# Scores of two sequences per call on four row groups, and a second spread of v in the other group's banks

## The edit

A call of `qk` now makes the scores of two sequences with eight matmuls of 32 rows and 256 columns, four of them on the four row groups, each group's result in a bank of its own; the four banks are banks 0 and 1 of both groups, whichever group the scores are of. For this the k and q projections write in another layout, in pieces; keys and queries are evicted in another shape, the queries in four instructions instead of two per group; and the laid-out keys of a group are two tiles of 512 columns instead of four. The second spread of v (d = 1) of each group goes into the other group's banks, and two matmuls ahead of the first group's third spread, whose result was not used, are gone. The order of work on all engines is new; some items in it moved between stages.

```diff
-W0_COLS = {"wk": 128, "wv": 128, "bv": 64, "vec": 2 * len(VEC), "bd": KV, "ones": VP, "wq": 512, "wo": 512}
+W0_COLS = {"wk": 128, "wv": 128, "bv": 64, "vec": 2 * len(VEC), "bd": KV // 2, "ones": VP, "wq": 512, "wo": 512}
...
-                         [("kbd", NB * GROUP), ("q2", NB * P), ("prob0", 2 * GROUP), ("prob1", 2 * GROUP),
+                         [("kbd", 2 * GROUP), ("q2", NB * P), ("prob0", 2 * GROUP), ("prob1", 2 * GROUP),
...
+        def spread_bank(i, d):
+
+            return T[1 - i if (i, d) in ((1, 1), (0, 1)) else i]["vrep"]
...
-        def queries(t):
-
-            return t["q2"].rearrange("p (b h t) -> p b h t", b=NB, h=2)
+        def queries(t, hs, h):
+
+            return t["q2"].rearrange("p (k b h t) -> p k b h t", k=2, b=2, h=2)[:, hs, :, h, :]
+
+        def pairs(ap):
+            return ap.rearrange("p (b t) -> p b t", b=2)
+
+        def parity(ap, b):
+
+            return ap.rearrange("p (q b t) -> p q b t", b=2, t=L)[:, :, b, :]
+
+        def score_bank(r):
+            return T[r // 2]["bank"][r % 2]
+
+        def k_bank(i):
+            return T[0]["bank"][0][:, 0:TOK] if i == 0 else T[1]["bank"][2][:, TOK:2 * TOK]
+
+        def q_bank(i, hs):
+            return T[0]["bank"][1 + 2 * hs][:, 0:TOK] if i == 0 else T[1]["bank"][3][:, hs * TOK:(hs + 1) * TOK]
+
+        def kbd_of(t, p):
+            return t["kbd"][:, p * GROUP:(p + 1) * GROUP].rearrange("p (h k s) -> p h k s", h=2, k=KV // 2)
+
+        def k_of(t, p):
+            return t["kT"].rearrange("p (h b s) -> p h b s", h=2, b=2)[:, :, p, :].unsqueeze(2)\
+                .broadcast_to([P, 2, KV // 2, L])
+
+        def own_head():
+            return bdmask.unsqueeze(1).unsqueeze(3).broadcast_to([P, 2, KV // 2, L])
...
                 pe.wait_ge(S["wk_in"], 16)
-                for c in range(2):
-                    for h in range(2):
-                        last = mm(T[i]["bank"][0][64 * h:64 * h + 64, 0:TOK], Wc("wk", c, 0, 64), half(T[i]["c"], c),
-                                  c == 0, c == 1)
+                for hs in range(2):
+                    for c in range(2):
+                        for r in range(4):
+                            last = mm(k_bank(i)[32 * r:32 * r + 32, hs * P:(hs + 1) * P], Wc("wk", c, 32 * hs, 32),
+                                      parity(half(T[i]["c"], c), r // 2), c == 0, c == 1)
                 last.then_inc(S["k_mm"], 1)
 
             def q_proj(i):
+
 
                 pe.wait_ge(D["x_in"][i], 16)
                 pe.wait_ge(S["wq_in"], 16)
-                for h in range(2):
-                    for c in range(2):
-                        last = mm(T[i]["bank"][1 + 2 * h][:, 0:TOK], Wc("wq", c, h * P), half(T[i]["x"], c), c == 0, c == 1)
-                    last.then_inc(S["q_mm"], 1)
+                for hs in range(2):
+                    for h in range(2):
+                        for c in range(2):
+                            for b in range(2):
+                                last = mm(q_bank(i, hs)[64 * b:64 * b + 64, h * P:(h + 1) * P],
+                                          Wc("wq", c, 64 * (2 * hs + h), 64), parity(half(T[i]["x"], c), b), c == 0, c == 1)
+                        last.then_inc(S["q_mm"], 1)
...
-            def qk(i, b):
+            def qk(i, p):
 
 
                 t = T[i]
-                if b == 0:
-                    pe.wait_ge(S["q_ev"], 2 * (i + 1))
+                if p == 0:
+                    pe.wait_ge(S["q_ev"], 4 * (i + 1))
                     pe.wait_ge(S["kbd"], i + 1)
                 else:
-                    pe.wait_ge(S["masked"], 8 * i + 2 * b)
-                    pe.wait_ge(S["kbdg"], (NB - 1) * i + b)
-                for gp in range(2):
-                    rows = slice(64 * gp, 64 * gp + 64)
-                    mm(t["bank"][gp][:, :], t["q2"][rows, b * P:(b + 1) * P], t["kbd"][rows, b * GROUP:(b + 1) * GROUP])\
-                        .then_inc(S["qk_mm"], 1)
+                    pe.wait_ge(S["kbdg"], i + 1)
+                if i or p:
+                    pe.wait_ge(S["masked"], 8 * i + 4 * p)
+                for hs in range(2):
+                    for r in range(4):
+                        rows = slice(32 * r, 32 * r + 32)
+                        q = 2 * hs + p
+                        last = mm(score_bank(r)[:, hs * TOK:(hs + 1) * TOK], t["q2"][rows, q * P:(q + 1) * P],
+                                  t["kbd"][rows, p * GROUP + hs * TOK:p * GROUP + (hs + 1) * TOK])
+                        if hs == 1:
+                            last.then_inc(S["qk_mm"], 1)
...
                 pe.wait_ge(S["xh1"], 2 * i + m + 1)
+                if m == 0:
+                    pe.wait_ge(S["masked"], 14 + 2 * i)
...
                     pe.wait_ge(S["x0"], 2 * (i + 1))
+                    if i == 1:
+                        pe.wait_ge(S["a"], 2)
...
+                elif (i, d) == (1, 1):
+                    pe.wait_ge(S["a"], PAIRS)
+                elif (i, d) == (0, 1):
+                    pe.wait_ge(S["x0"], 4)
                 else:
-                    pe.wait_ge(S["a"], PAIRS * i + d)
-                if (i, d) == (0, 2):
-                    for h in range(2):
-                        mm(T[i]["vrep"][:, h * CM:h * CM + TOK], C["ident"], W["wg"][:, 0:TOK])
+                    pe.wait_ge(S["a"], PAIRS * i + (1 if d == 2 and i in (1, 0) else d))
                 for h in range(2):
                     j = 2 * d + h
                     rows = slice(32 * (j % 4), 32 * (j % 4) + 32)
-                    last = mm(T[i]["vrep"][:, h * CM:(h + 1) * CM], C["sel0" if j < 4 else "sel1"][rows, :],
+                    last = mm(spread_bank(i, d)[:, h * CM:(h + 1) * CM], C["sel0" if j < 4 else "sel1"][rows, :],
...
-                pe.wait_ge(S["a"], PAIRS * (i + 1))
+                pe.wait_ge(S["a"], PAIRS + 2 if i == 0 else 2 * PAIRS)
...
-            warm(0, 5); v_proj(0); k_proj(0); q_proj(0); qk(0, 0); v_proj(1); k_proj(1); qk(0, 1); tr(0, 0, 0)
-            q_proj(1); tr(0, 0, 1); qk(0, 2); pv(0, 0); tr(0, 1, 0); qk(0, 3); tr(0, 1, 1); qk(1, 0)
-            tr(0, 2, 0); pv(0, 1); tr(0, 2, 1); qk(1, 1); tr(0, 3, 0); pv(0, 2); tr(0, 3, 1); tr(1, 0, 0)
-            qk(1, 2); pv(0, 3); tr(1, 0, 1); centerw(0); wo(0, 0); wo(0, 1); tr(1, 1, 0); pv(1, 0); tr(1, 1, 1)
-            qk(1, 3); tr(1, 2, 0); pv(1, 1); tr1(0, 0); tr1(0, 1); tr(1, 2, 1); w1mm(0); tr(1, 3, 0); pv(1, 2)
-            tr(1, 3, 1); w2mm(0, 0); w2mm(0, 1); w2mm(0, 2); w2mm(0, 3); pv(1, 3); w2mm(0, 4); wo(1, 0)
-            wo(1, 1); dec1(0); v1mm(0); k1mm(0); r1mm(0); tr1(1, 0); dec2(0); tr1(1, 1); vrep(0, 0); w1mm(1)
-            vrep(0, 1); w2mm(1, 0); w2mm(1, 1); w2mm(1, 2); gmm(0); vrep(0, 2); w2mm(1, 3); v1mm(1); dec1(1)
-            vrep(0, 3); k1mm(1); r1mm(1); dec2(1); vrep(1, 0); w2mm(1, 4); rukmm(0); vrep(1, 1); wob(0, 1)
-            wob(0, 0); vrep(1, 2); gmm(1); acc(0, 0); acc(0, 1); vrep(1, 3); varg(0, 0); varg(0, 1); rukmm(1)
-            wob(1, 1); wob(1, 0); wo1(0, 0); acc(1, 0); acc(1, 1); tr2(0, 0); varg(1, 0); varg(1, 1); wo1(0, 1)
-            fkmm(0, 0); wo1(1, 0); tr2(0, 1); wo1(1, 1); frmm(0, 0); fvmm(0, 0); tr2(1, 0); frmm(0, 1)
-            tr2(1, 1); fkmm(0, 1); fkmm(1, 0); frmm(1, 0); fvmm(0, 1); fkmm(1, 1); fvmm(1, 0); frmm(1, 1)
-            fvmm(1, 1)
+            warm(0, 5); v_proj(0); k_proj(0); q_proj(0); qk(0, 0); k_proj(1); q_proj(1); tr(0, 0, 0); qk(0, 1)
+            tr(0, 0, 1); v_proj(1); tr(0, 1, 0); pv(0, 0); tr(0, 1, 1); centerw(0); tr(0, 2, 0); qk(1, 0)
+            tr(0, 2, 1); pv(0, 1); tr(0, 3, 0); pv(0, 2); tr(0, 3, 1); tr(1, 0, 0); qk(1, 1); pv(0, 3)
+            tr(1, 0, 1); wo(0, 0); wo(0, 1); tr(1, 1, 0); tr(1, 1, 1); pv(1, 0); tr(1, 2, 0); pv(1, 1)
+            tr1(0, 0); tr1(0, 1); tr(1, 2, 1); w1mm(0); tr(1, 3, 0); pv(1, 2); tr(1, 3, 1); w2mm(0, 0)
+            w2mm(0, 1); w2mm(0, 2); w2mm(0, 3); pv(1, 3); w2mm(0, 4); wo(1, 0); wo(1, 1); dec1(0); v1mm(0)
+            k1mm(0); r1mm(0); dec2(0); vrep(0, 0); vrep(0, 1); tr1(1, 0); tr1(1, 1); gmm(0); w1mm(1); vrep(0, 2)
+            w2mm(1, 0); w2mm(1, 1); w2mm(1, 2); w2mm(1, 3); rukmm(0); w2mm(1, 4); v1mm(1); dec1(1); vrep(0, 3)
+            k1mm(1); r1mm(1); vrep(1, 0); vrep(1, 1); dec2(1); gmm(1); acc(0, 0); vrep(1, 2); wob(0, 0)
+            acc(0, 1); wob(0, 1); varg(0, 0); vrep(1, 3); varg(0, 1); rukmm(1); wob(1, 0); wo1(0, 0); wo1(0, 1)
+            acc(1, 0); acc(1, 1); tr2(0, 0); varg(1, 0); wob(1, 1); tr2(0, 1); varg(1, 1); fkmm(0, 0); wo1(1, 0)
+            frmm(0, 0); wo1(1, 1); fvmm(0, 0); tr2(1, 0); fkmm(0, 1); frmm(0, 1); tr2(1, 1); fvmm(0, 1)
+            fkmm(1, 0); frmm(1, 0); fkmm(1, 1); fvmm(1, 0); frmm(1, 1); fvmm(1, 1)
...
-                v.tensor_scalar(T[i]["kT"], T[i]["bank"][0][:, 0:TOK], V("bk", 0), None, ALU.add).then_inc(S["k_ev"], 1)
-
-            def kbdf(i, b=0):
+                if i == 1:
+                    dve.wait_ge(S["v_mm"], 2)
```

(130 more changed lines are left out.)

18 lines of the change are left out of this document (2 added, 16 removed).

## What the kernel has to compute

```python
# attention: 32 query heads of 8 values, 8 key/value heads
q = hidden @ Wq + bq; k = ctx @ Wk + bk; v = ctx @ Wv + bv
scores = einsum('bkgld,bksd->bkgls', q, k) * scale + mask
attn = softmax(scores)
out = einsum('bkgls,bksd->bkgld', attn, v) @ Wo + bo
x = layer_norm(out + hidden) * gamma + beta
# RWKV time mixing: five mixed inputs, then
w = exp(-exp(time_decay + tanh(x5[1] @ decay_w1) @ decay_w2))
r, k, v, g = x5[3] @ Wr.T, x5[0] @ Wk.T, x5[2] @ Wv.T, silu(x5[4] @ Wg.T)
def step(s, rkvw):                      # per head of 8, over time
    a = k_t[:, :, :, None] * v_t[:, :, None, :]
    out = einsum('bhk,bhkd->bhd', r_t, u * a + s)
    return (a + w_t[:, :, :, None] * s, out)
x = x + (group_norm(att) * g) @ Wo.T
# channel mixing
x = x + sigmoid(xr @ ffn_Wr.T) * (square(relu(xk @ ffn_Wk.T)) @ ffn_Wv.T)
```

## Baseline

| | |
|---|---|
| median of 3 runs | 120.91 us (120.69 to 122.7) |
| the profiled execution | 120.15 us, span 118.4 us |
| spans of the cores | 117.4 to 118.4 us |
| PE busy | 107.8 us (91%) |
| DVE busy | 88.3 us (75%) |
| ACT busy | 70.5 us (60%) |
| POOL busy | 75.0 us (63%) |
| POOL key products, 128x512, x6 | 6.6 us, 1110 ns each |
| chain that ended last | PE 50%, DVE 22%, issue 8%, ACT 8%, DMA 6%, POOL 2% |

### Profiler output for the unedited kernel

One profiled execution on the slowest core, in us unless ns is written; L12 is line 12 of the kernel. 1 busy time (PEld: TensorE's weight loads), 2 busy tenths in 40 slices (PEclk: granted clock), 3 DMA queues, 4 the chain that ended last, 5 costly groups with the idle time before them and its releaser, 6 DMA issues.

```text
span 118.4 us, 2446 instructions; the slowest of 8 cores (117.4 to 118.4 us)
## 1 busy us (share of the span) xinstructions
PE 107.8 (91%) x894; PEld 75.0 (63%) x894; DVE 88.3 (75%) x175; ACT 70.5 (60%) x178; POOL 75.0 (63%) x85
## 2 busy tenths in 40 slices
PE   6666999999999869889999999999999998999990
PEld 5454556555696457667867676855852864788960
DVE  0033599999789893489718999999999995789442
ACT  1303046788697959994979349154008917977950
POOL 8008398889999946059248698999999650500060
PEclk9999999999999999999999999999999999999999
DMA  2999999700000000000000000000000000000013
GB/s 45 187 284 275 364 349 297 273 21 6 3 3 6 3 0 6 0 0 0 0 0 6 0 0 0 0 0 0 6 0 0 0 3 0 8 0 0 0 44 133
DMA packets 3468, 6.86 MB, mean 58 GB/s; under 512 B 896, under 2 KB 1920, under 8 KB 3200
## 3 DMA queue, kind: packets, MB, share of 16 engines
q1 hardware_dynamic: 2880, 6.17, 16.4%
q10 hardware_dynamic: 576, 0.54, 2.1%
HBM read 6.18 MB, written 0.52 MB: 57 GB/s over the span
## 4 chain that ended last, share of the span: by engine, by line
PE 50%; DVE 22%; issue 8%; ACT 8%; DMA 6%; POOL 2%; SPq 1%; DVEq 0%
PE bank L293 44%; DVE wide L774 9%; DMA w_sb<-w 6%; PE bank L359 5%; DVE wide L765 4%; POOL wide L1105 2%; DVE wide L652 2%; ACT wide L871 1%; ACT wide L865 1%; DVE mx L659 1%; DVE stat L677 1%; DVE wide L779 1%; PE bank L566 1%; ACT stat L886 1%; ACT stat L888 1%
## 5 line engine op out<-in xcount | busy, mean ns | idle before, releaser
L293 PE MATMUL bank<-mid,w_sb 128*128 128x256 f32 (+3 forms) x160 | 28.0, 358 | 1.1 <-ACT mid L945 0.8
L293 PEld LDWEIGHTS bank<-mid,w_sb 128*128 128x128 f32 (+2 forms) x160 | 21.6, 183 | 8.1 <-issue 3.7
L1105 POOL TENSOR_TENSOR wide<-wide,mx 128x512 f32<-128x512 f32 x16 | 16.9, 1067 | 5.2 <-DVE mx L659 5.2
L774 DVE TENSOR_TENSOR_SCAN wide<-bank,wide 128x512 f32<-128x512 f32 x16 | 18.5, 1205 | 0.4
L1197 POOL TENSOR_TENSOR wide<-small,wide 128x1024 f32<-128x1024 f32 x7 | 16.7, 2397 | 2.0 <-DVE wide L774 2.0
L293 PE MATMUL bank<-w_sb,mid 128*128 128x256 f32 x64 | 15.9, 384 | 0.0
L652 DVE TENSOR_TENSOR wide<-bank,mk 128x512 f32<-128x512 f32 x16 | 10.5, 683 | 4.5 <-PE bank L293 4.4
L865 ACT ACTIVATE wide<-wide 128x512 f32<-128x512 f32 x16 | 10.0, 631 | 5.6 <-POOL wide L1105 5.6
L1215 POOL TENSOR_TENSOR mid<-mid,xn 128x512 f32<-128x512 f32 x8 | 9.9, 1236 | 5.3 <-DVE mid L741 5.0
L293 PEld LDWEIGHTS bank<-w_sb,mid 128*128 128x128 f32 x64 | 11.6, 190 | 2.5 <-issue 1.0
L765 DVE TENSOR_TENSOR wide<-small,bank 128x1008 f32<-128x1008 f32 x8 | 9.5, 1190 | 2.8 <-PE bank L293 2.7
(11 more groups left out here) (120 smaller groups left out, 197.9 us busy)
## 6 DMA issues: line engine op xcount, KB each, us to landing
w_sb<-w SPq DMA_DIRECT2D x1, 1536.0 KB, 15.2
w_sb<-w SPq DMA_DIRECT2D x1, 1120.0 KB, 11.7
small<-cT SPq DMA_DIRECT2D x2, 256.0 KB, 7.0
small<-xT SPq DMA_DIRECT2D x2, 256.0 KB, 8.1
w_sb<-w SPq DMA_DIRECT2D x2, 256.0 KB, 8.5
xb<-xtok SPq DMA_DIRECT2D x2, 256.0 KB, 10.7
out<-mid SPq DMA_DIRECT2D x4, 128.0 KB, 1.8
rowv_sb<-rowv SPq DMA_DIRECT2D x1, 384.0 KB, 9.7
```

The costliest lines, as they stand in the source:

```text
L293: return nc.tensor.matmul(out, lhsT, rhs, start=start, stop=stop, skip_group_check=True)
L774: v.tensor_tensor_scan(column(T[i]["a"], j), T[i]["bank"][0][:, :], column(T[i]["a"], j), 0.0, ALU.mult, ALU.add).then_inc(S["s"], 1)
L1105: g.tensor_tensor(p, p, maxima(T[i], b, gp).unsqueeze(2).broadcast_to([P, KV, L]), ALU.subtract)\
```

## Timing with the edit

Run time went down by 1.3%.

The changed kernel took 119.69 us (median of 15 runs, 118.59 to 121.92), the kernel before 120.82 us (15 runs). The ratio is 0.987, with a 95% interval of 0.984 to 0.990: 1.3% faster, about 1.6 us, where 2.5 us were forecast (the two medians over all runs lie 1.1 us apart). The gain is within 2%, to which the prediction gave a chance of 0.45; it gave 0.48 to more than 2%. The profiled execution took 119.69 us.

A forecast was written before the change was run, and what follows sets the result against it. The prediction took TensorE as full in the score stage with VectorE almost as full, and VectorE as full in the outer products and scans. 120.9 - 1.8 (scores) - 0.6 (filler) - 0.2 (banks) = 118.3 us; predicted 118.4, range 116.2 to 121.0.

The forecast's parts named there:

- A call of two sequences costs what a call of one did: Score stage: if four row groups overlap as two do, a two-sequence call takes about 1.06 us; TensorE loses 4.2 us.
- The projections in pieces cost the same: k and q projections: column-group work of smaller pieces stays cheap, so they should cost about what they did.
- 1.8 of the 4.2 us of score time reach the end, as VectorE is nearly full: Score stage: VectorE's masks and maxima are unchanged, with about 0.7 us idle in 16 us; 1.8 us gain allowed.
- The filler is worth 0.6 us: Two filler matmuls ahead of v's third spread: 0.9 us of TensorE removed, 0.6 us counted, since TensorE bounds that stretch.
- The second spread in the other group's banks is worth 0.2 us: Second spread of v: VectorE no longer waits for a bank but is then full anyway, so 0.2 us gain.
- Nothing is taken from the last 20 us: End of the kernel: no gain was counted in the last 20 us.
- The strongest way to the other side: four masks per call leave VectorE idle 0.6 us a call: Score calls: waits for four masks idle VectorE about 0.6 us each; with four smaller query evictions first, 121.5 us.
- The sum: Whole kernel: 120.9 less 1.8 for scores, 0.6 for filler and 0.2 for banks gives 118.3 us.

## Review

### Why the prediction was right in its direction and range, and too high in its gain

**The main cause.** The change was worth what was forecast on a core that nothing else held up, but the new order put the centring of v's weights, four matmuls of 1.1 us, about 10 us earlier, before its weights had surely landed. In the profile four cores of eight waited there for 0.20 to 2.11 us with all of TensorE behind the wait, and they are the four that ended last (116.6 to 117.9 us; the others 115.0 to 115.5). Not all of that distance is the wait: three of them also began their first scores 0.5 us or more after the last of the other four, and for the one that waited only 0.20 us that late start is most of it. The time is that of the slowest core. With that one call put back where the kernel before had it, all eight cores of the profile ended at 115.4 to 116.4 us and the kernel took 118.4 us against 120.8 us before, ratio 0.9815, where the changed kernel had 0.989 on the same chip.

**A call of two sequences costs what a call of one did.** Right. It was put at 1.06 us and took 1.08 us. The Trainium skill, in "TensorEngine Tiling (Array Packing)", section Key Properties, says that different tiles can run their weight loads and matmuls in parallel; the trace agrees, with eight matmuls of 256 columns on four row groups in the time of two matmuls of 512 columns on two.

**The projections in pieces cost the same.** Right: k's took 1.08 us (1.04 to 1.06 before), and q's of the first group 1.97 us, as the projection of 1.97 us before. TensorE's busy time fell by 4.3 us, where scores and filler together were to take 5.1 us out of it; the other 0.8 us was not traced.

**1.8 of the 4.2 us of score time reach the end, as VectorE is nearly full.** Near in size, and right on what limits the gain. From the first score to the first output projection the time fell from 21.97 to 20.75 us, 1.2 us. In that stretch the waits of VectorE of 0.15 us or more, after its first mask, were these in the kernel before:

```profile
20.27 1.29 DVE L652 TENSOR_TENSOR wide<-bank,mk 128x512 f32<-128x512 f32 x2 [0.23 <-PE bank L293]
22.92 0.69 DVE L652 TENSOR_TENSOR wide<-bank,mk 128x512 f32<-128x512 f32 x1 [0.18 <-PE bank L293]
31.54 0.69 DVE L652 TENSOR_TENSOR wide<-bank,mk 128x512 f32<-128x512 f32 x1 [0.79 <-PE bank L293]
33.24 0.29 DVE L664 TENSOR_TENSOR small<-bank,small 128x128 f32<-128x128 f32 x1 [0.29 <-ACT small L881]
```

They are 1.5 us, and 0.5 us is left of them on a core without the wait for the load: what was gained is VectorE's idle time. From the first output projection to the first outer product the time fell from 28.60 to 27.63 us, 1.0 us, of which 0.44 us is two calls of transposes of the second group (0.22 us each in the chain of waits) that now stand behind the first spread instead of ahead of it. That part is the order's and not the scores'; how much of the other 0.5 us is the scores' was not tested. What the step leaves out is that it does not hold the other way round. With every score matmul issued twice the kernel got slower by 3.3 to 4.2 us for 3.4 us of added TensorE time, so that nothing of it was absorbed.

**The filler is worth 0.6 us.** Wrong in size and in place. With the filler alone taken out of the kernel before, the cores at full clock gained 0.17 us on average. The price came from the stretch of 51 to 60 us, where TensorE is full and VectorE has room, but the filler stood at 68.6 us, where VectorE is busy 7.21 of 7.40 us: its third outer product came 8.42 us after its first either way, and only the fourth came 0.2 us earlier.

**The second spread in the other group's banks is worth 0.2 us.** Not borne out. The stage from first outer product to end of last scan went from 33.3 to 33.1 us, and the kernel before without its filler also took 33.1 us, so nothing is left for the banks there. With the new order and the spreads at home the cores at a full clock were 3.8 us slower: the banks make this order possible, and the order replaces one that did without.

**Nothing is taken from the last 20 us.** From the end of the last scan to the end of the kernel the time fell by about 0.2 us, 22.6 to 22.4 us, for reasons that no run separates.

**The strongest way to the other side: four masks per call leave VectorE idle 0.6 us a call.** It did not happen: on a core without the wait for the load, VectorE waited for scores once more after the first, for 0.17 us. But it was close. With the score matmuls issued twice, calls of 1.93 us, VectorE waited 0.96, 0.53 and 1.03 us at them. The other half of this rival, the smaller query evictions ahead of the first call, cost 0.15 us: TensorE's wait for them was 0.56 us and is 0.71 us.

**The sum.** For a core with no wait it holds: 106.5 us from first score to end before, 103.9 to 104.0 us after, 2.5 us against the forecast 2.6. That it holds so closely is partly luck, as filler and banks were priced 0.6 us too high and the moved transposes and the end of the kernel, 0.6 us together, were not priced at all. The step that failed is the one from one core to the slowest of eight: the prediction read one core and gave the new order no price, although the diff shows a call with a wait for a load moved ahead of score calls. That term was 1.1 us, the difference between the two medians on one chip. When that load lands differs from core to core: on the eight cores of the kernel before it took 11.7 to 15.9 us from issue to landing and cost nothing, since the call stood at 32 to 33 us.
